# Ten tiles of key and query projections moved from the loop over local head pairs to the steps of the global attention

**Profiler page.** One profiled execution on the slowest core, in us unless ns is written; L12 is line 12 of the kernel. 1 busy time (PEld: TensorE's weight loads), 2 busy tenths in 40 slices (PEclk: granted clock), 3 DMA queues, 4 the chain that ended last, 5 costly groups with the idle time before them and its releaser, 6 DMA issues. The chain is left out here.

```text
span 397.4 us, 5959 instructions; the slowest of 8 cores (393.5 to 397.4 us)
## 1 busy us (share of the span) xinstructions
PE 340.1 (86%) x1935; PEld 280.3 (71%) x1935; DVE 299.9 (75%) x750; ACT 230.4 (58%) x464; POOL 154.0 (39%) x90
## 2 busy tenths in 40 slices
PE   0339869889999999999999999999974787989896
PEld 0238667769678978888888888888853565778684
DVE  1876574754567679878988799979878779798974
ACT  3464654552577937687678768898661436353410
POOL 0055252630006622747273726566481224153200
PEclk9958997969999999999999999999996699899999
DMA  7998180200002093272008114523222470502001
GB/s 162 308 294 311 13 300 9 106 0 2 1 2 106 2 265 161 30 262 65 18 0 291 34 77 123 194 105 110 106 106 106 143 281 0 211 8 100 0 1 54
DMA packets 12127, 44.36 MB, mean 112 GB/s; under 512 B 1088, under 2 KB 4160, under 8 KB 8640
## 3 DMA queue, kind: packets, MB, share of 16 engines
q1 hardware_dynamic: 10944, 39.78, 29.9%
q10 hardware_dynamic: 1152, 4.19, 3.4%
HBM read 43.45 MB, written 0.52 MB: 111 GB/s over the span
## 5 line engine op out<-in xcount | busy, mean ns | idle before, releaser
L137 POOL TENSOR_TENSOR w_lo<-w_raw,w_hi 128x1024 fp32r<-128x1024 f32 (+1 forms) x39 | 89.1, 2302 | 85.3 <-ACT w_hi L125 85.3
L703 PE MATMUL side<-w_hi,hT_hi 128*128 128x512 f32 (+3 forms) x152 | 43.2, 410 | 9.0 <-DVE hT_lo L1024 8.0
L643 ACT ACTIVATE prob<-prob,negmax 128x256 f32<-128x256 f32 (+1 forms) x60 | 33.4, 561 | 15.5 <-DVE negmax L1121 15.5
L125 ACT ACTIVATE w_hi<-w_raw 128x1024 fp32r<-128x1024 f32 (+1 forms) x40 | 38.7, 1009 | 4.9 <-DMA w_raw<-wq 4.9
L703 PE MATMUL side<-w_lo,hT_hi 128*128 128x512 f32 (+3 forms) x152 | 39.5, 385 | 0.0
L703 PE MATMUL side<-w_hi,hT_lo 128*128 128x512 f32 (+3 forms) x152 | 38.5, 377 | 0.0
L703 PEld LDWEIGHTS side<-w_hi,hT_hi 128*128 128x128 f32 x152 | 27.0, 207 | 13.4 <-DVE hT_lo L1024 8.2
L1121 DVE CUSTOM_DVE_ANT_0 prob<-ps_s,mask_sb 128x256 f32<-128x256 f32 (+1 forms) x60 | 26.9, 486 | 12.4 <-PE ps_s L847 12.3
L721 PE MATMUL side<-ident,xg 128*128 128x128 f32 x64 | 14.0, 351 | 23.3 <-ACT xg L509 15.8
L615 ACT ACTIVATE pt_hi<-ps_p 128x512 fp32r<-128x512 f32 (+1 forms) x45 | 22.0, 524 | 19.3 <-PE ps_p L862 19.3
L703 PEld LDWEIGHTS side<-w_lo,hT_hi 128*128 128x128 f32 x152 | 29.1, 204 | 4.8
(11 more groups left out here) (200 smaller groups left out, 908.0 us busy)
## 6 DMA issues: line engine op xcount, KB each, us to landing
xg<-x_groups SPq DMA_DIRECT2D x16, 256.0 KB, 8.3
w_raw<-wo SPq DMA_DIRECT2D x4, 1024.0 KB, 4.8
w_raw<-wq SPq DMA_DIRECT2D x3, 1024.0 KB, 9.7
w_raw<-wk SPq DMA_DIRECT2D x3, 1024.0 KB, 9.8
w_raw<-wv SPq DMA_DIRECT2D x3, 1024.0 KB, 6.2
w_late_raw<-wd SPq DMA_DIRECT2D x3, 1024.0 KB, 6.8
w_mod<-wmod SPq DMA_DIRECT2D x4, 512.0 KB, 9.7
rope_sb<-wmod ACTq DMA_DIRECT2D x4, 512.0 KB, 6.3
```

The lines of the kernel that those rows point to most:

```text
L125: self.nc.scalar.activation(self.parts(u)[0][:, part, 0:n], raw[:, part, 0:n], ACT.Copy).then_inc(self.hi_done, 1)
L137: self.nc.gpsimd.tensor_tensor(self.parts(u)[1][:, part, 0:n], self.raw_place(u)[0][:, part, 0:n], f32(self.parts(u)[0][:, part, 0:n]), AL ...
L643: nc.scalar.activation(row, row, ACT.Exp, bias=negmax[:, c:c + 1], scale=-1.0, accum_out=den[:, c:c + 1]).then_inc(exped, 1)
L703: last = nc.tensor.matmul(out, left[a][:, c, left_cols], right[b][:, c, right_cols], start=(k == 0), stop=(k == 3 * n_chunks - 1))
```

**Old kernel.**

| | before |
|---|---|
| time, median of 3 runs (range) | 400.25 us (398.68 to 400.77) |
| profiled execution, its time / span of its slowest core | 399.58 us / 397.4 us |
| busy in that span: TensorE, VectorE, ScalarE, GpSimd | 340.1, 299.9, 230.4, 154.0 us |
| TensorE's 40 slices of 9.9 us, tenths busy | 0339869889999999999999999999974787989896 |
| global attention, about | 106 to 139.5 us |
| 15 local pairs, about | 140 to 297 us |

**Reference program.**

```python
mod = (silu(c) @ wmod)                         # six rows: shift, scale, gate, twice
h = layernorm(x) * (1 + ca) + sa
q, k, v = h @ Wq.T, h @ Wk.T, h @ Wv.T         # 32 heads x 64
q, k = rope(q), rope(k)
out = concat(window_attention(q[:30], k[:30], v[:30]), causal_attention(q[30:], k[30:], v[30:]))
x = x + ga * (out @ Wo.T + bo)
h = layernorm(x) * (1 + cb) + sb
f = silu(h @ w_gate) * (h @ w_up)
x = x + gb * (keep_two_largest_of_four(f) @ w_down)
```

**Change tried.** The three K and two Q units of octet 1 run in the global attention, after steps 3, 6, 7, 10 and 11, instead of in pairs 0 to 2. The other 25 units of the pair loop are spread anew over its 15 pairs: pairs 1, 2, 5, 6 and 13 hold one unit each, the others two as before. In pair 2 `None` keeps the place after the first query tile empty. `K1` is split ahead of the first row's exponentials instead of after steps 4 and 5, and `Q1` after steps 4 and 5 instead of 8 and 9. By the new queue `K2`, `Q2`, `V2`, `K3`, `Q3` are split in pairs 0, 1, 2, 3, 4 (before: 1, 2, 3, 5, 6). The values of all four global rows accumulate in `ps_o`, where before they alternated between `ps_o` and a bank of the side ring; so a row's first values now wait for the output of the row ahead. Four tiles change their place in SBUF.

```diff
@@ -164,19 +164,19 @@
 G_ROWS = 4
 G_STEPS = G_ROWS * 4
 
-GLOBAL_SIDE = {-1: [("V", 0, 2)], G_STEPS - 2: [("TK", 0)], G_STEPS - 1: [("TQ", 0)]}
+GLOBAL_SIDE = {-1: [("V", 0, 2)], 3: [("K", 1, 0)], 6: [("K", 1, 1)], 7: [("K", 1, 2)], 10: [("Q", 1, 0)], 11: [("Q", 1, 1)],
+               G_STEPS - 2: [("TK", 0)], G_STEPS - 1: [("TQ", 0)]}
 
 PAIRS = LOCAL_HEADS // 2
 
-PAIR_UNITS = [[("K", 1, 0), ("K", 1, 1)], [("K", 1, 2), ("Q", 1, 0)], [("Q", 1, 1), ("V", 1, 0)], [("V", 1, 1), ("V", 1, 2)],
-              [("K", 2, 0), ("K", 2, 1)], [("K", 2, 2), ("Q", 2, 0)], [("Q", 2, 1), ("V", 2, 0)], [("V", 2, 1), ("V", 2, 2)],
-              [("K", 3, 0), ("K", 3, 1)], [("K", 3, 2), ("Q", 3, 0)], [("Q", 3, 1), ("O", 0, 0)], [("O", 0, 1), ("V", 3, 0)],
-              [("V", 3, 1), ("V", 3, 2)], [("O", 1, 0), ("O", 1, 1)], [("O", 2, 0), ("O", 2, 1)]]
+PAIR_UNITS = [[("V", 1, 0), ("V", 1, 1)], [("V", 1, 2)], [None, ("K", 2, 0)], [("K", 2, 1), ("K", 2, 2)], [("Q", 2, 0), ("Q", 2, 1)],
+              [("V", 2, 0)], [("V", 2, 1)], [("V", 2, 2), ("K", 3, 0)], [("K", 3, 1), ("K", 3, 2)], [("Q", 3, 0), ("Q", 3, 1)],
+              [("O", 0, 0), ("O", 0, 1)], [("V", 3, 0), ("V", 3, 1)], [("V", 3, 2), ("O", 1, 0)], [("O", 1, 1)], [("O", 2, 0), ("O", 2, 1)]]
 
 
 def first_units(j):
 
-    return ([("TK", j + 1)] if j + 1 < PAIRS else []) + PAIR_UNITS[j][:1]
+    return ([("TK", j + 1)] if j + 1 < PAIRS else []) + [u for u in PAIR_UNITS[j][:1] if u]
 
 
 def second_units(j):
@@ -247,13 +247,13 @@
     else:
         LATE.setdefault(max(LAST_USE[_v] if _v in FFN_STEPS else -1, max(LATE, default=-1)), []).append(_u)
 
-PAIR_SPLITS, _queue = {}, []
+PAIR_SPLITS, _queue = {}, [(_u, _h, _s) for _g in GLOBAL_SIDE.values() for _s in _g for _u in SPLIT_AFTER.get(_s, []) if _u not in ("K1", "Q1", "V1") for _h in range(2)]
 for _j in range(PAIRS + 1):
     _queue += [(_u, _h, _s) for _s in (first_units(_j) + second_units(_j) if _j < PAIRS else []) for _u in SPLIT_AFTER.get(_s, []) for _h in range(2)]
     _n = 2 if _j < PAIRS else len(_queue)
     PAIR_SPLITS[_j], _queue = _queue[:_n], _queue[_n:]
 
-GLOBAL_SPLITS = {4 * (_i // 2 + 1) + _i % 2: [(_u, _i % 2)] for _i, _u in enumerate(_u for _u in ("K1", "Q1", "V1") for _ in range(2))}
+GLOBAL_SPLITS = {-1: [("K1", 0), ("K1", 1)], 4: [("Q1", 0)], 5: [("Q1", 1)], 12: [("V1", 0)], 13: [("V1", 1)]}
 SPLIT_BEFORE = {("T", 2, 3): ["V0"]}
 
 
@@ -295,6 +295,8 @@
         turn = sb("rope_parts", [P, ROPE_RING, 2, OCT], F32, hold)
         q_tok = [sb("q_tok0", [P, OWN, OCT], F32, hold)]
         k_tok = [sb("k_tok0", [P, LT, OCT], F32, hold)]
+        q_tok.append(sb("q_tok1", [P, OWN, OCT], F32, hold))
+        k_tok.append(sb("k_tok1", [P, LT, OCT], F32, hold))
         v_tok = [sb("v_tok0", [P, LT, 8, 2 * D], F32R, hold)]
 
         with ExitStack() as first:
@@ -320,9 +322,8 @@
         x1 = sb("x1", [P, OWN, HID], F32, hold)
         yacc = sb("yacc", [P, OWN, HID], F32, hold)
         gates = sb("gates", [P, 2, HID], F32, hold)
-        q_tok.append(sb("q_tok1", [P, OWN, OCT]))
-        k_tok.append(sb("k_tok1", [P, LT, OCT]))
         v_tok.append(sb("v_tok1", [P, LT, 8, 2 * D], F32R))
+        aT_hi = sb("aT_hi", [P, 2, 4, OWN * P], F32R)
         q_hi = sb("q_hi", [P, 2, OWN * P], F32R)
         q_lo = sb("q_lo", [P, 2, OWN * P], F32R)
         k_hi = sb("k_hi", [P, 2, KEYS], F32R)
@@ -332,7 +333,6 @@
         pt_lo = sb("pt_lo", [P, 10 * P], F32R)
         both = sb("both", [P, 2, OWN * P])
         aT = sb("aT", [P, 4, OWN * P])
-        aT_hi = sb("aT_hi", [P, 2, 4, OWN * P], F32R)
         aT_lo = sb("aT_lo", [P, 2, 4, OWN * P], F32R)
 
 
@@ -371,10 +371,6 @@
 
         def hT(k):
             return (hT0_hi, hT0_lo) if k == 0 else (hTg_hi, hTg_lo)
-
-        def g_bank(r):
-
-            return ps_o if r % 2 else bank(("TQ", 0))
 
         def g_row(r):
             return divmod(r, 2)
@@ -455,8 +451,6 @@
                             n, out = 2 * P, kg_tok[:, 2 * u[2]:2 * u[2] + 2, :].rearrange("p t n -> p (t n)")
                             if u[1] > 0:
                                 pool.wait_ge(side_done, NUMBER["KT", u[1] - 1] + 1)
-                        if u == ("Q", 1, 0):
-                            pool.wait_ge(g_out, G_ROWS)
                         if kind in ("Q", "K") and u[1] >= 2:
                             pool.wait_ge(side_done, NUMBER["TQ", 4 * (u[1] - 1) - 1] + 1)
                         pool.wait_ge(side_read, NUMBER[u] + 1)
@@ -596,6 +590,8 @@
 
                 for u in GLOBAL_SIDE[-1]:
                     side(u)
+                for name, h in GLOBAL_SPLITS[-1]:
+                    w.high(act, name, (side_done, last_use(name)), (h,))
                 g_exponents(0, range(4))
                 for s in range(G_STEPS):
                     r, ch = divmod(s, 4)
@@ -745,8 +741,6 @@
                             last = nc.tensor.transpose(out[:, i * P:(i + 1) * P], kg_tok[:, i, :], ident[:, :])
                     elif kind in ("TK", "TQ"):
                         o, j = divmod(u[1], 4)
-                        if u == ("TQ", 0):
-                            pe.wait_ge(g_out, G_ROWS - 1)
                         pe.wait_ge(rope_done, ROPED.index((kind[1], o, 2 if kind == "TK" else 1)) + 1)
                         tok, tiles = (k_tok, LT) if kind == "TK" else (q_tok, OWN)
                         for t in range(tiles):
@@ -802,13 +796,13 @@
                 def g_values(r, ch):
                     hd = g_row(r)[0]
                     n, tiles = 4 * r + ch, g_width(r, ch) // P
-                    if ch == 0 and r >= 2:
-                        pe.wait_ge(g_out, r - 1)
+                    if ch == 0 and r > 0:
+                        pe.wait_ge(g_out, r)
                     pe.wait_ge(g_pt_lo, n + 1)
                     for b in range(tiles):
                         s = 4 * ch + b
                         for m, pt in enumerate((ptg_hi, ptg_lo)):
-                            last = nc.tensor.matmul(g_bank(r)[:, 0:2 * D], pt[:, n % PT_RING, b * P:(b + 1) * P], vg[:, s, hd, :],
+                            last = nc.tensor.matmul(ps_o[:, 0:2 * D], pt[:, n % PT_RING, b * P:(b + 1) * P], vg[:, s, hd, :],
                                                     start=(s == 0 and m == 0), stop=(ch == 3 and b == tiles - 1 and m == 1))
                     last.then_inc(g_pv, 1)
 
@@ -1084,9 +1078,9 @@
                     dve.wait_ge(g_rden, r + 1)
                     dve.wait_ge(g_pv, 4 * (r + 1))
                     out, inverse = ag_tok[:, qt, hd * D:(hd + 1) * D], rden[:, r % 2:r % 2 + 1]
-                    nc.vector.tensor_scalar(out, g_bank(r)[:, 0:D], inverse, None, ALU.mult).then_inc(g_half, 1)
+                    nc.vector.tensor_scalar(out, ps_o[:, 0:D], inverse, None, ALU.mult).then_inc(g_half, 1)
                     dve.wait_ge(g_half, r + 1)
-                    nc.vector.scalar_tensor_tensor(out, g_bank(r)[:, D:2 * D], inverse, out, ALU.mult, ALU.add).then_inc(g_out, 1)
+                    nc.vector.scalar_tensor_tensor(out, ps_o[:, D:2 * D], inverse, out, ALU.mult, ALU.add).then_inc(g_out, 1)
 
                 dve.wait_ge(mask_loaded, 16)
                 g_row_max(0, 0)
```

**Estimate beforehand.** TensorE was taken to bound the kernel on both sides of the move, so only its idle time could change: 6 + 1 + 1.5 + 1 - 1.5 - 0.71 gave +7 us, shaded to +6, so 406.3 us, range 399.5 to 411.5.

**Outcome.** Run time went up by 6.5%.

The changed kernel takes 424.75 us (median, 423.56 to 426.34) against 399.47 us before, 25.3 us slower; the recorded ratio of the two, measured beside each other, is 1.0645 (95% interval 1.0613 to 1.0677). The span of the slowest core grew from 397.4 to 421.3 us.

What follows compares the result with a forecast made beforehand.

Steps and rivals of the forecast that it cites:

- pairs with one unit: Pairs 1, 5, 6, 13 and 2: some 1.3 us of TensorE idle each behind the softmax chain, 6 us together.
- pair 0: Pair 0 of the local pairs: it loses its 0.71 us of TensorE idle time.
- single output bank: Global attention: one output bank costs about 0.4 us for each of three rows, 1 us together.
- filled waits: The moved units fill about 1.5 us of waits that were already there, taken off the sum.
- TensorE bounds both stages: Global attention and pairs: TensorE is full in both, so some 15 us of work moves and nothing is removed.
- K1's split: Global attention: K1's two copies, 1.0 us each, go ahead of the first exponentials and cost 1.5 us.
- K2's load: Pair 0: K2 is split just when its load, behind the residual's loads, lands, costing 1 us.
- The other side: Single-unit pairs hide their softmax chain, moved units fill global waits, ending at 397.5 us; chance of faster 0.11.

**Why the prediction was wrong.**

The prediction said 406.3 us, slower by 6 us, with a range up to 411.5; the kernel took 424.75. The direction was right, the size was not. The step that failed is the assumption that a new wait costs only its own length, at a clock that stays full; beside it, the term for pairs with one unit was too small by 5 us. The main cause of the outcome is in two parts of about equal size. Five units were taken out of pairs that need them to cover the softmax chain, so that of 14.9 us of work taken out the pairs gave back only 3.9 us (11.0 us lost); and two weight splits were put where they make TensorE wait, after which its clock ran at half for 13 us in the global attention and again from pair 1 into pair 2 (11.9 us).

The "mended" kernel below is the changed kernel with two edits: K1 is split behind an earlier unit, and K2 is loaded ahead of the residual. It took 413.69 us (1.0318 of before). By the two stages of one core each (global attention and pairs: 39.9 and 157.1 us before, 62.7 and 158.8 us after, 56.4 and 153.2 us mended) the loss of 24.5 us adds up like this, with 14.9 us as the work of five units of 2.98 us:

| part | from the kernels | us | predicted |
|---|---|---|---|
| pairs with one unit | 153.2 us in the mended pairs, less (157.1 - 14.9) | 11.0 | 6, less 0.7 in pair 0 |
| K1 split ahead of the first exponentials | 62.7 - 56.4 us in the global stage | 6.3 | 1.5 |
| K2 split before its load had landed | 158.8 - 153.2 us in the pairs | 5.6 | 1 |
| single output bank, less filled waits | 56.4 - 39.9 - 14.9 us | 1.6 | -0.5 |

The predicted column is the prediction's terms; the last row is 1 us for the bank, less 1.5 us of filled waits. The mended kernel's time, some 12.7 us above before, agrees with the first and last rows. The stages are those of core 0 before and after and of core 5 mended; on cores 3 and 4 of the mended kernel the pairs took 155.2 and 155.1 us, about 2 more, because the half clock came in pair 6 too.

- **TensorE bounds both stages, so 15 us of work only moves.** Right for the global stage: in the mended kernel it grew by 16.5 us for 14.9 us of work. In the pairs the step stopped holding as soon as a pair had one unit. The prediction read about 3 us of TensorE's idle time over both stages before; the windows give 2.0 us (39.9 less 37.93 busy) and 3.4 us (157.1 less 153.68).
- **Pairs with one unit: 6 us.** That such a pair is held by its softmax chain was right, and the term was too small. The prediction gave each pair 1.3 us, ahead of the transposes that need the divided weights. Where the single unit runs ahead of the second scores, the traces show the wait ahead of the values, 1.55 us for the last low part of the weights: the unit's own split and two row maxima stand ahead of that part in VectorE's order. In pair 2 it is 1.1 us ahead of the transposes in front of the second scores, about where the prediction had it. In sum the visible waits of the five pairs are 7.3 us in the mended kernel, close to 6, in part by luck, as the place was another. What was left out is the rest: pair 5 ran partly at half clock (10.80 us, where pair 6, made up like it, took 9.20 at full clock), and a pair lost some 0.4 us more than its wait: pair 6 takes 9.20 us where 10.21 - 2.98 = 7.23 us would be left, 1.97 us lost for 1.55 us seen idle. Filler work shows most plainly that such a pair is not bounded by TensorE: 11.9 us more of matmuls in four of these pairs lengthened the stage by 3.0 us and left the time at 411.73 us. Where the single unit runs matters as well: behind the second scores instead of ahead of them the stage is 3.3 us shorter, of which some 1.6 us is the half clock that pair 5 no longer had.
- **K1's split: 1.5 us.** The wait itself was sized well, 1.40 us. What failed is that the term took a full clock for granted. After that wait it was 0.50 for 13.4 us. With only this split moved in the kernel before, and no unit, the stage went from 39.9 to about 50.7 us on four of the cores and to more on the others, so the split alone does it; with the split put behind an earlier unit of the changed kernel, where ScalarE had idled for 1.6 us and, one instruction on, for 2.2 us, the clock stayed full and the stage was 56.4 us. Two states of the clock, 1.2 and 2.4 GHz, are what the Trainium skill states (TensorE: Matmul & The Clock Gate, section What's actually happening). On core 0 of the changed kernel the trace agrees, with granted clocks of 0.50 and 1.00 alone; six other cores also show 0.81, for 6 to 15 us in the tail.
- **K2's load: 1 us.** The prediction named the load behind the residual's loads and took ScalarE's stall for a small one. It was 3.83 us, it held the whole of pair 0's weights behind it, TensorE waited 2.45 us, and the clock fell again: pair 1 took 14.7 us. With the load issued earlier it took 9.2 us. Here too the missing step is the clock, and the wait itself was larger than the term.
- **The output bank, the filled waits and pair 0: 1 - 1.5 - 0.7 us.** Three rows waited 2.4 us in all for the output of the row ahead, where 1 us had been allowed. The other waits of the global stage fell only from 2.0 to 1.2 us, and the wait of pair 0 from 0.71 to 0.38 us.
- **The other side.** The case for a faster kernel needed pairs with one unit that hide their chain. None does: with its unit behind the second scores, the better place, each still waits 1.10 us or more.

**What to carry to other kernels.**

Work that TensorE does between the steps of a softmax is not only load, it is cover: before it is moved out of a loop, look at what else stands between a step's scores and the first instruction that waits for them, since here 14.9 us less work made the loop only 3.9 us shorter. Ask of every instruction that changes its place in an engine's program what stands behind it in that program: two copies of 1.0 us and one load that was not there cost 11.9 us. And where TensorE runs without gaps at full clock, price a new wait by what the clock does behind it too.

**What was not expected of the hardware.**

- A wait of 1.40 us cost 6.3 us of the stage: the clock was at 0.50 for 13.4 us after it, while TensorE was busy for 13.37 of 13.40 us. In the kernel with only K1's split moved, the half clock lasted about 24 us on four cores, 37 us on one and 51 us, almost to the end of the stage, on three.
- The length of a wait does not settle it. In one and the same run the wait of 1.55 us in pair 6 left the clock of core 5 at 1.00 (9.20 us for the pair), while on core 3 the pair took 10.90 us at 0.83. Taking one wait away moved the half clock to other places: with K2 loaded earlier it came in pairs 5 and 6 on all cores, and the pairs fell by 3.7 us where pair 1 alone had fallen by 5.5. What decides between the two was not found.
- The table load ahead of the exponentials took 1.28 us, on every core and in every run, and on core 0 of the changed kernel 1.31 us passed from the end of the copies ahead of it to the first exponential. The Trainium skill (ScalarE: Activation LUTs, section What ACT_TABLE_LOAD costs) has about 1.28 us for the load itself and, with a drain, about 2.66 us for a switch. The load agrees; for the switch the measurement decides here.
